# A six-stage transformer kernel: router logits from four column tiles and one transpose, the shared expert's up moved, the output stored in halves

## The diff under test

The router takes its own weights (32 columns, in stage 6 the 16 columns twice) as TensorE weights and streams xnT, so that each token tile lands in its own 32 partitions of one bank, transposed. VectorE copies that to SBUF, TensorE turns it with one transpose, placed between the two halves of the first up, and the softmax reads it. In stage 6 the last group of experts leaves the loop, the shared expert's up is put ahead of the downs of experts 14 and 15, and its product ahead of their additions. The output is stored in two halves, the first once the shared expert has been added to it.

```diff
@@ -422,7 +422,8 @@
         hid0 = [kaT[:, 0, :], kaT[:, 1, :], qaT[:, 0, :], qaT[:, 1, :]] + [pa[:, k, :, :].rearrange("p t k -> p (t k)") for k in range(2)]
         hid = [kaT[:, 0, :], kaT[:, 1, :], qaT[:, 0, :], qaT[:, 1, :]]
         wr0 = sb("wr0", [P, DC, E0])
-        wr1 = sb("wr1", [P, DC, E1])
+        wr1 = sb("wr1", [P, DC, E0])
+        rT = sb("rT", [P, P])
         bias1 = sb("bias1", [P, E1])
         merge_i = sb("merge_i", [P, 1], I32)
         merge_f = sb("merge_f", [P, 1])
@@ -438,6 +439,8 @@
         we = sb("we", [P, TT, NX])
         router_loaded = sem("router_loaded")
         we_loaded = [sem(f"we_loaded{k}") for k in range(NB)]
+        r_projected = sem("r_projected")
+        r_copied = sem("r_copied")
         r_scored = sem("r_scored")
         r_shifted = sem("r_shifted")
         r_exped = sem("r_exped")
@@ -602,7 +605,8 @@
                 load_expert(a["gu1"], a["dn1"], I1, E1, 0)
 
             sp.dma_start(wr0[:], a["wr0"]).then_inc(router_loaded, 16)
-            sp.dma_start(wr1[:], a["wr1"]).then_inc(router_loaded, 16)
+            for k in range(E0 // E1):
+                sp.dma_start(wr1[:, :, k * E1:(k + 1) * E1], a["wr1"]).then_inc(router_loaded, 16)
             sp.dma_start(bias1[:], a["bias1"].broadcast_to([P, E1])).then_inc(router_loaded, 16)
             for q in range(P // E0):
                 sp.dma_start(merge_i[q * E0:(q + 1) * E0, :], a["merge"]).then_inc(router_loaded, 16)
@@ -612,7 +616,7 @@
             if 2 in stages:
                 l0_attn()
             if 3 in stages:
-                sp.wait_ge(router_loaded, 128)
+                sp.wait_ge(router_loaded, 144)
                 l0_ffn()
             if 4 in stages:
                 l1_xattn()
@@ -620,13 +624,14 @@
                 l1_attn()
             if 6 in stages:
                 l1_ffn()
-            sp.wait_ge(dve_done, 1)
-            sp.dma_start(od, x[:]).then_inc(stored, 16)
+            for h in range(2):
+                sp.wait_ge(dve_done, h + 1)
+                sp.dma_start(od[:, 2 * h:2 * h + 2, :], x[:, 2 * h:2 * h + 2, :]).then_inc(stored, 16)
             sp.wait_ge(mask_loaded, 16)
-            sp.wait_ge(router_loaded, 128)
+            sp.wait_ge(router_loaded, 144)
             sp.wait_ge(w0_loaded, 32)
             sp.wait_ge(wo_loaded, 32)
-            sp.wait_ge(stored, 16)
+            sp.wait_ge(stored, 32)
 
         @block.tensor
         def _(pe):
@@ -844,16 +849,22 @@
                                 if u == 1 and t % 2 == 1:
                                     mm.then_inc(a_out, 1)
 
-            def router(r, w, ne):
-                for t in range(TT):
-                    for c in range(DC):
-                        mm = pe.matmul(bank[7][:, t * ne:(t + 1) * ne], xnT[:, c, t * P:(t + 1) * P], w[:, c, :],
-                                       start=(c == 0), stop=(c == DC - 1))
-                mm.then_inc(r_scored, 1)
-
-            def up(k, n, width, loaded):
+            def router(w):
+                for c in range(DC):
+                    for t in range(TT):
+                        mm = pe.matmul(bank[7][t * E0:(t + 1) * E0, P:2 * P], w[:, c, :], xnT[:, c, t * P:(t + 1) * P],
+                                       start=(c == 0), stop=(c == DC - 1), skip_group_check=True)
+                mm.then_inc(r_projected, 1)
+
+            def turn_logits(r):
+                pe.wait_ge(r_copied, r * R1 + 1)
+                pe.transpose(bank[7][:, 0:P], rT[:], ident).then_inc(r_scored, 1)
+
+            def up(k, n, width, loaded, between=None):
                 pe.wait_ge(we_loaded[k], loaded)
                 for j in range(2):
+                    if j and between:
+                        between()
                     for c in range(DC):
                         mm = pe.matmul(bank[2 * (k % 2) + j][0:width, :], wgu[k][:, c, j, 0:width], xnT[:, c, :],
                                        start=(c == 0), stop=(c == DC - 1))
@@ -868,38 +879,49 @@
                         mm.then_inc(e_half_down, 1)
                 mm.then_inc(e_down, 1)
 
-            def experts(n0, first, count, width, one_more, weigh):
-
-
-                def group(i, between=None):
-                    for k in range(0, NB, 2):
-                        n = n0 + i * NB + k
-                        up(k, n, width, 32 * (first + i + 1))
-                        up(k + 1, n + 1, width, 32 * (first + i + 1))
-                        if between:
-                            between()
-                            between = None
-                        pe.wait_ge(e_added, n + 1)
-                        down(k, n, width)
-                        down(k + 1, n + 1, width)
-
-                group(0, weigh)
-                with pe.Fori(1, count // NB) as i:
-                    group(i)
-                if one_more:
-                    n = n0 + count
-                    up(0, n, width, 32 * (first + count // NB + 1))
+            def experts(n0, first, count, width, turn, weigh):
+
+                def pair(i, k):
+                    n = n0 + i * NB + k
                     pe.wait_ge(e_added, n + 1)
-                    down(0, n, width)
+                    down(k, n, width)
+                    down(k + 1, n + 1, width)
+
+                def lift(i, k, between=None):
+                    n = n0 + i * NB + k
+                    up(k, n, width, 32 * (first + i + 1), between)
+                    up(k + 1, n + 1, width, 32 * (first + i + 1))
+
+                lift(0, 0, turn)
+                weigh()
+                pair(0, 0)
+                lift(0, 2)
+                pair(0, 2)
+                last = count // NB - 1
+                with pe.Fori(1, last) as i:
+                    for k in (0, 2):
+                        lift(i, k)
+                        pair(i, k)
+                lift(last, 0)
+                pair(last, 0)
+                lift(last, 2)
+                n = n0 + count
+                pe.wait_ge(hid_ready, n - 1)
+                up(0, n, width, 32 * (first + count // NB + 1))
+                pair(last, 2)
+                pe.wait_ge(e_added, n)
+                down(0, n, width)
 
             def l0_ffn():
-                pe.wait_ge(router_loaded, 128)
-                router(0, wr0, E0)
+                pe.wait_ge(router_loaded, 144)
+                router(wr0)
 
                 def up_rows(b):
                     if b >= 3:
                         pe.wait_ge(f_mixed, b - 2)
                     for u in range(2):
+                        if b == 0 and u:
+                            turn_logits(0)
                         for c in range(DC):
                             mm = pe.matmul(bank[2 * (b % 3) + u], wfu[:, c, u, b * P:(b + 1) * P], xnT[:, c, :],
                                            start=(c == 0), stop=(c == DC - 1))
@@ -936,9 +958,9 @@
                     down_rows(b)
 
             def l1_ffn():
-                pe.wait_ge(router_loaded, 128)
-                router(1, wr1, E1)
-                experts(N1, 0, E1, I1, True, lambda: pe.wait_ge(we_ready, 1))
+                pe.wait_ge(router_loaded, 144)
+                router(wr1)
+                experts(N1, 0, E1, I1, lambda: turn_logits(1), lambda: pe.wait_ge(we_ready, 1))
 
             def key_bank(n, m):
@@ -1913,9 +1935,11 @@
 
             def softmax_rows(r, ne):
 
+                v.wait_ge(r_projected, r * R1 + 1)
+                v.tensor_copy(rT[:], bank[7][:, P:2 * P]).then_inc(r_copied, 1)
                 v.wait_ge(r_scored, r * R1 + 1)
                 p = pr[:, :, 0:ne]
-                logits = bank[7][:, 0:TT * ne].rearrange("p (t e) -> p t e", t=TT)
+                logits = bank[7][:, 0:P].rearrange("p (t e) -> p t e", t=TT)[:, :, 0:ne]
                 if r == 1:
                     chain(v.tensor_tensor(p, logits, bias1[:].unsqueeze(1).broadcast_to([P, TT, E1]), ALU.add))
                     logits = p
@@ -2002,20 +2026,32 @@
                             v.wait_ge(e_half_down, n + 1)
                         if t == 2:
                             v.wait_ge(e_down, n + 1)
+                        if t == 2 and isinstance(e, int) and e == E1:
+                            ins.then_inc(dve_done, 1)
                         ins = v.scalar_tensor_tensor(x[:, t, :], bank[4 + 2 * (k % 2) + t // 2][:, (t % 2) * D:(t % 2 + 1) * D],
                                                      we[:, t, bass.ds(e, 1)], x[:, t, :], ALU.mult, ALU.add)
                     ins.then_inc(e_added, 1)
                     v.wait_ge(e_added, n + 2)
-                with v.Fori(0, count // NB) as i:
+                with v.Fori(0, count // NB - 1) as i:
                     for k in range(0, NB, 2):
                         n = n0 + i * NB + k
                         hidden(k, n)
                         hidden(k + 1, n + 1)
                         add(k, n, i * NB + k)
                         add(k + 1, n + 1, i * NB + k + 1)
+                n = n0 + count - NB
```

(15 more changed lines are left out.)

## What the kernel has to compute

```python
# stage 3 (layer 0): 32 experts, the best 8 of a token, merged into 8 groups
logits = jnp.einsum('th,eh->te', x, gate_weight)
probs = softmax(logits)
top_val, top_idx = top_k(probs, 8)
...
# stage 6 (layer 1): 16 experts of 256 -> 128 -> 256, the best 2 of a token, and a shared one
logits = xt @ Wr.T + bias
probs = softmax(logits)
topk_val, topk_idx = top_k(probs, 2)
w = topk_val / (sum(topk_val) + EPS)
g = jnp.einsum('th,ehi->tei', xt, Wg)
u = jnp.einsum('th,ehi->tei', xt, Wu)
y = jnp.einsum('tei,eih->teh', silu(g) * u, Wd)
routed = jnp.einsum('tke,tk,teh->th', oh, w, y)
shared = silu(xt @ sWg) * (xt @ sWu) @ sWd
x = x + routed + shared
```

## The kernel as it stood

| what | before |
|---|---|
| median of 3 runs | 954.07 us (952.79 to 956.1) |
| the profiled execution: its time, its span | 954.37 us, 952.3 us |
| TensorE matmuls busy, its weight loads busy | 888.9 us (93%), 597.4 us (63%) |
| VectorE busy, ScalarE busy | 396.7 us (42%), 445.6 us (47%) |
| mean granted clock of TensorE | 0.971 |
| granted clock, 322 to 326 us (router of stage 3), 326 to 331 us, 331 to 337 us | 0.50, 0.75, 1.00 |
| granted clock, 852 to 855.5 us (router of stage 6), 855.5 to 861 us, 861 to 864 us | 0.50, 0.50, 1.00 |
| store of the output, issue to landing | 512 KB, 2.9 us |

### Its profile

One profiled execution on the slowest core, in us unless ns is written; L12 is line 12 of the kernel. 1 busy time (PEld: TensorE's weight loads), 2 busy tenths in 40 slices (PEclk: granted clock), 3 DMA queues, 4 the chain that ended last, 5 costly groups with the idle time before them and its releaser, 6 DMA issues.

```text
span 952.3 us, 27864 instructions
## 1 busy us (share of the span) xinstructions
PE 888.9 (93%) x11560; PEld 597.4 (63%) x11560; DVE 396.7 (42%) x875; ACT 445.6 (47%) x826; POOL 34.5 (4%) x56
## 2 busy tenths in 40 slices
PE   6899996999999799999999999999999996779997
PEld 4788884677677545566556565666666664565554
DVE  4677774454445533323232332323232322545444
ACT  2777772232223133665556655566556564431110
POOL 0111110000000000000000000000000000300000
PEclk9999997999999799999999999999999998779999
DMA  4333341111225000323342334334343314001221
GB/s 129 62 62 62 62 95 54 45 44 44 79 82 175 1 0 1 74 40 74 69 81 44 70 69 74 74 49 72 62 80 67 59 19 108 1 1 53 80 66 39
DMA packets 57289, 57.75 MB, mean 61 GB/s; under 512 B 13300, under 2 KB 53236, under 8 KB 56052
## 3 DMA queue, kind: packets, MB, share of 16 engines
q1 hardware_dynamic: 57204, 56.47, 26.4%
HBM read 41.94 MB, written 0.52 MB: 45 GB/s over the span
## 4 chain that ended last, share of the span: by engine, by line
PE 80%; ACT 5%; DMA 5%; DVE 5%; issue 3%; SPq 2%; DVEq 1%
PE banks L1022 10%; PE banks L963 8%; PE banks L990 7%; PE banks L858 6%; PE banks L1037 6%; PE banks L795 6%; DMA qaT<-r_heads 4%; ACT wa L1408 3%; PE banks L841 3%; PE banks L865 3%; PE banks L812 3%; PE banks L904 2%; PE banks L747 2%; PE banks L689 2%; PE banks L698 2%
## 5 line engine op out<-in xcount | busy, mean ns | idle before, releaser
L1408 ACT ACTIVATE wa<-banks 128x1024 f32<-128x1024 f32 x192 | 186.1, 1021 | 129.2 <-PE banks L1022 129.2
L1022 PE MATMUL banks<-q1bd,k1n 32*128 32x256 f32 (+1 forms) x1664 | 118.7, 399 | 10.6 <-DVE k1n L1793 5.4
L990 PE MATMUL banks<-w,big 128*32 128x256 f32 x1664 | 109.3, 381 | 0.0
L963 PE MATMUL banks<-big,w 128*32 128x384 f32 (+1 forms) x1024 | 102.5, 518 | 0.0
L1037 PE MATMUL banks<-wa,big 128*32 128x128 f32 x3072 | 101.5, 273 | 0.0
L1037 PEld LDWEIGHTS banks<-wa,big 128*32 128x32 f32 x3072 | 87.5, 110 | 15.3 <-issue 1.0
L1022 PEld LDWEIGHTS banks<-q1bd,k1n 32*128 32x128 f32 (+1 forms) x1664 | 73.9, 180 | 35.0 <-ACT wa L1408 12.9
L990 PEld LDWEIGHTS banks<-w,big 128*32 128x32 f32 x1664 | 50.0, 110 | 58.3 <-issue 37.6
L1798 DVE COPY big<-banks 128x256 f32<-128x256 f32 x100 | 42.4, 424 | 100.3 <-PE banks L990 99.4
L858 PE MATMUL banks<-xnT,ffn_w 128*128 128x512 f32 x136 | 62.6, 614 | 0.0
L795 PE MATMUL banks<-xnT,wa 128*128 128x512 f32 x128 | 58.0, 607 | 0.8 <-ACT xnT L1270 0.8
(11 more groups left out here) (282 smaller groups left out, 1259.3 us busy)
## 6 DMA issues: line engine op xcount, KB each, us to landing
big<-in_ctxT SPq DMA_DIRECT2D x24, 384.0 KB, 4.5
qaT<-r_heads SPq DMA_DIRECT2D x96, 96.0 KB, 3.2
wa<-in_wa SPq DMA_DIRECT2D x8, 1024.0 KB, 4.8
ffn_w<-in_gu SPq DMA_DIRECT2D x17, 256.0 KB, 2.7
big<-in_ctxT SPq DMA_DIRECT2D x8, 512.0 KB, 4.7
qaT<-r_heads SPq DMA_DIRECT2D x28, 128.0 KB, 4.0
ctx_k<-in_ctxT SPq DMA_DIRECT2D x27, 128.0 KB, 2.0
ctx_v<-in_ctxT SPq DMA_DIRECT2D x26, 128.0 KB, 2.0
```

The source lines that it names most:

```text
L963: mm = pe.matmul(key_bank(n, m)[own, 0:w], w1[:, 1, c, m * P + q * QR:m * P + (q + 1) * QR], ctxc[j][:, :, c, :], start=(c == 0), stop=(c ...
L990: mm = pe.matmul(value_bank(b, t)[own], ctxc[j][:, t - CHUNK[j], c, own], w1[:, 2, c, :], start=(c == 0), stop=(c == DC - 1), skip_group_c ...
L1022: mm = pe.matmul(bank[4 + q][0:keys, m * 256:(m + 1) * 256], k1n[j % 2][own, m, o:o + keys], q1bd[u][own, m, :, :].rearrange("p h q -> p ( ...
L1408: act.activation(p1_half(t, m)[0:keys, :], pair[2 + m][0:keys, :], ACT.Exp, scale=HD1 ** -0.5).then_inc(p1_ready, 1)
```

## Measured

Change in run time: -0.8%.

| | before | after |
|---|---|---|
| first timing, median | 953.88 us (4 runs, 952.79 to 956.1) | 945.27 us (4 runs, 943.14 to 945.79) |
| second timing, median | 953.48 us (10 runs, 949.39 to 954.41) | 946.94 us (5 runs, 944.2 to 948.23) |
| the profiled execution: its time, its span | 954.37 us, 952.3 us | 945.49 us, 943.7 us |

The first timing gives 8.6 us faster, a ratio of 0.992 (95% interval 0.9901 to 0.9939). The second gives 0.9934 (0.992 to 0.9947), 6.5 us. The forecast was 3.6 us.

The account below looks back on a forecast made before the run. TensorE (93% busy) was taken to bound the kernel; routers 1.8 us (0.9 us in each of two stages) plus tail 1.8 us made 3.6 us off 954.07 us, about 950.4 us, range 948.0 to 952.8 us.

Parts of the forecast that it names:

- the routers' gain: Start of stages 3 and 6: half of 1.8 us net counted, 0.9 us a stage, 1.8 us in all.
- the tail: End of stage 6: 1.3 us from a wait that goes, about 0.5 us from the store, 1.8 us in all.
- The router's own length: Stages 3 and 6: sixteen router records shrink from 3.56 us (3.59 in stage 3) to about 1.1 us at half clock.
- The transpose: Behind the new router in stages 3 and 6: an added cost of about 0.5 us on TensorE.
- The selection chain: Behind the router: starts about 1.6 us later, ends near 861.8 us, still ahead of its user.
- If the clock rises at the same moment as now, the freed time goes to ups at half speed: Start of stages 3 and 6: reason to count only half of the 1.8 us net, 0.9 us a stage.
- the removed wait: Last up of stage 6: its 1.5 us wait for SiLU and product goes; 1.3 us kept, as VectorE becomes the limit.
- the store: End of the kernel: a last half of 256 KB should take about 0.5 us less than the whole's 3.4 us.
- Outside these stretches I expect the same times: Code outside the two post-normalization stretches and the last stage's tail: unchanged, within the runs' spread of 3.3 us.
- The strongest way to the other side: Peeled loops and column tiles stall fetching or hold the clock low 2 us longer in both stages: near 955 us; slower, 0.06.

Follow-up runs that it names:

- tail alone (old router): Kernel before with only the shared expert's up put ahead of the last two downs and the output stored in halves: 950.96 us, ratio 0.9982.
- four-tile routers alone: Kernel before with only the routers in four column tiles and the transpose, experts' order and single store as before: 948.29 us, ratio 0.9958.
- four-tile router three times: Kernel with only the new routers, old experts' order and single store, each router's matmuls issued three times over: 950.94 us, ratio 0.9987.

## Looking back

### Why the prediction was right in direction and wrong in size

The kernel became faster by 8.6 us (6.5 us in a second timing) where 3.6 us were forecast. **The main cause: the routers' gain, forecast at 0.9 us in each of two stages, was 2.77 and 2.55 us, because the old router's busy time had not brought the rise of TensorE's clock any nearer. So the 2.4 us that were cut from it in each stage counted in full, and not by half.** Of the 8.6 us the two profiles put 5.3 us on the routers, 2.15 us on the tail and 1.1 us on code that did not change. Here "the first up" is the experts' first large product behind the router, with 512 columns to a matmul.

- *The router's own length* was right. Forecast: 3.56 us to about 1.1 us at half clock; measured: 1.08 us in both stages, and 2.4 us less from its first record to the first up, where 2.3 us were forecast. The Trainium skill, "TensorEngine Tiling (Array Packing)", section Tiling Modes, says that different tiles can load weights and multiply in parallel. The trace agrees, as sixteen records of 0.42 us each lie within 1.08 us.
- *The transpose* was forecast at 0.5 us and cost less: its record took 0.42 us at half clock and 0.27 us at full clock, and the ups behind it began 0.2 and 0.1 us after it had begun. The selection chain (softmax, top values, expert weights) was to end later and still be in time. In stage 6 it ended 9.4 us after the router's first record where it was 8.0 us, and 1.1 us ahead of the first down. VectorE's products wait for it, and in the second profile of the changed kernel the down waited 0.3 us for a product. Little was lost there.
- *"If the clock rises at the same moment as now, the freed time goes to ups at half speed"* was the step that failed; it halved 1.8 us to 0.9 us a stage. The time from the router's first record to the rise was 6.3 us (stage 3) and 8.8 us (stage 6) before, and 2.9 and 5.5 us after: 3.4 and 3.3 us sooner, though the router is only 2.4 us shorter. With the 1.8 us taken whole, the same sum would have given 5.4 us.
- *The old router's time did not count towards the rise.* With the old router issued twice, TensorE was busy with it for 6.8 us and the clock stayed low; the rise came 3.5 and 5.4 us after the first up, about as with the router once (2.9 and 5.4 us), and the stretches grew by its whole added length, 3.7 and 3.4 us; the kernel took 959.4 us against 953.5 us. With the old router moved behind the first up, the rise came 3.6 and 4.2 us after the stage's first record instead of 6.3 and 8.8 us.
- *The four-tile router's time did count, in the one kernel that tests it.* With it issued three times, so that 2.7 and 2.4 us went by to the first up (3.4 us with the old router), the clock rose 0.4 us ahead of the first up in stage 6, which it did in no profile with the old router. The stretches took 13.7 and 10.0 us against 15.2 and 13.05 us: 1.6 and 3.0 us less than with the old router, against 2.4 and 3.25 us with the four-tile router issued once. In the change itself this is the smaller part. The clock was low behind the first up for 1.9 and 4.5 us instead of 2.9 and 5.4 us, which is worth about 0.5 us a stage, an estimate from sixteen up records that took 7.03 us at full clock and 9.81 us with 5.4 us of low clock among them. Two profiles of the changed kernel differ in this distance by 0.7 and 0.9 us, so part of it can be chance; the runs do not tell these apart.
- The Trainium skill, "TensorE: Matmul & The Clock Gate", Part 1, says that the low clock is the default and that activity releases it. The traces agree for the ups and for the four-tile router; the old router's records, busy for 6.8 us when issued twice, did not release it. Which trait of it made the difference (its weights, the columns streamed, the ratio of weight loads to columns, the column tiles) was not tried apart.
- *The tail* was forecast at 1.8 us, 1.3 us for the removed wait and 0.5 us for the store; the trace has 1.67 us up to the last down and 0.48 us behind it, 2.15 us. The wait of 1.5 us is gone. Each half store took 2.2 us from issue to landing where the whole took 2.9 us, 0.7 us less, and VectorE's queue of twelve additions took 0.2 us of that back. With this part alone the kernel took 950.96 us against 952.22 us, 1.3 us by medians, with an interval up to 3.2 us.
- *"Outside these stretches I expect the same times"* missed by 1.1 us in the profiles, 0.4 us before the router of stage 3 and 0.7 us between it and that of stage 6. The cause stays open. The clock has other low stretches between the two routers, which lie differently over the same code: around the start of stage 5 it was low from 802.9 to 820.0 us before and from 802.5 to 816.2 us after, 3.4 us less, while early in stage 4 a low stretch from 382.7 to 386.1 us is new, 3.4 us more. In time they cancel; what each is worth depends on what runs in it. Such scatter may also be why the first timing (8.6 us) and the second (6.5 us) differ, which is not shown. The parts by themselves give 3.9 and 1.3 us. How much of the 8.6 us belongs to it can't be told from these runs.

The strongest way to the other side was that the new loop bodies and the column tiles stall, or hold the clock low for about 2 us longer in both stages. For the clock that was the right place with the wrong sign: it was low for 3.3 to 3.4 us less. Of a stall the trace shows nothing: from the first down of the last stage to the end of the last down it took 81.09 us, against 82.76 us.

### What to carry to other kernels

Where TensorE's clock is low at the start of a stage, look at what TensorE does first. In this kernel a small product that took 128x128 weights and streamed 16 or 32 columns left the clock low for as long as it lasted, even when issued twice (6.8 us), and cost its whole length and not half of it. With the narrow operand on the weight side and the wide one streamed, in four column tiles, the same product took 1.08 us instead of 3.56 us; the price was a copy, a transpose and a result that came 1.4 us later against the router's start.

Moving such a product behind dense work moves the clock too: with the old router behind the first up the rise came 2.7 and 4.7 us sooner after the stage's first record. But check the chain that hangs on its result. There the first down waited 2.03 us for it, the granted clock fell again for 3.4 us, sixteen down records took 5.38 us instead of 3.62 us, and the kernel took 954.01 us against 952.22 us.

### What the runs showed of the hardware that was not expected

The distance from the first record of a stage's work to the rise of the granted clock, in us:

| kernel | stage 3: from router, from first up | stage 6: from router, from first up |
|---|---|---|
| before | 6.3, 2.9 | 8.8, 5.4 |
| tail alone (old router) | 6.6, 3.2 | 8.9, 5.5 |
| old router twice | 10.3, 3.5 | 12.3, 5.4 |
| old router behind the first up | -, 3.6 | -, 4.2 |
| after | 2.9, 1.9 | 5.5, 4.5 |
| after, second profile | 3.6, 2.6 | 4.6, 3.6 |
| four-tile routers alone | 3.6, 2.6 | 3.5, 2.5 |
| four-tile router three times | 3.6, 0.9 | 2.1, -0.4 |

With the old router it never came less than 2.9 us after the first up; with the four-tile router it came 2.1 to 5.5 us after the router's own first record. There is one profile of each kernel and two of the changed one, and these two differ by 0.7 us in stage 3 and 0.9 us in stage 6, which the runs leave unexplained. The clock can also fall or not fall over the same code: early in stage 4 TensorE waits 0.48 us and then 1.29 us within 2.3 us, in the kernel before and in the kernel after. Before, the clock stayed at 1.00; after, it fell 1.0 us behind the second wait and was low for 3.4 us. And code that is the same can gain or lose by such stretches: the projection of stage 5, sixteen records, took 6.91 us before, 7.08 us after, 6.23 us in the second profile of the changed kernel and 5.84 us with the routers alone.
